# Second layer of an expert network: high and low parts of W2 as one 512-column operand, the halves summed by VectorE

## What was changed

`w2h` and `w2l` become one tensor, in which the high and the low part of each block of 128 hidden rows lie side by side, 512 columns. In `down`, the matmuls of hh by the high part and of hh by the low part are one matmul of 512 columns (`both`); hl by the high part stays a matmul of 256 columns into the left half (`rest`). Each 128-row tile has a bank of its own (6 and 7) in every pair. `y_mm` and `y_added` count tiles. VectorE adds the bias to the left half of the bank and then adds the right half to that sum, for each tile; the second add waits for the first (`y_first`).

```diff
-        w2h = sb("w2h", [P, E, KH, D], F32R)
-        w2l = sb("w2l", [P, E, KH, D], F32R)
+        w2 = sb("w2", [P, E, KH, 2, D], F32R)
+        w2h, w2l = w2[:, :, :, 0, :], w2[:, :, :, 1, :]
...
+        y_first = sem("y_first")
...
-                        low(w_high, PIECES + SB * i + b + 1, w2l[:, bass.ds(e, 1), 2 * k:2 * k + 2, :].rearrange("p a k d -> p (a k d)"), stage[b],
-                            w2h[:, bass.ds(e, 1), 2 * k:2 * k + 2, :].rearrange("p a k d -> p (a k d)").bitcast(F32))
+                        low(w_high, PIECES + SB * i + b + 1, w2l[:, bass.ds(e, 1), 2 * k:2 * k + 2, :].rearrange("p a k d -> p (a k) d"),
+                            stage[b].rearrange("p (k d) -> p k d", k=2),
+                            w2h[:, bass.ds(e, 1), 2 * k:2 * k + 2, :].rearrange("p a k d -> p (a k) d").bitcast(F32))
...
             def down(i, u, e):
                 j, b = UN * i + u, u % 2
-                wait_from(pe, y_added, j - 1)
+
+                def both(n, k):
+                    return nc.tensor.matmul(bank[6 + n], hh[b][:, k * PAIR + n * P:k * PAIR + (n + 1) * P],
+                                            w2[:, bass.ds(e, 1), k, :, :].rearrange("p a w d -> p (a w d)"), start=(k == 0), stop=(k == KH - 1))
+
+                def rest(n, k):
+                    nc.tensor.matmul(bank[6 + n][:, 0:D], hl[b][:, k * PAIR + n * P:k * PAIR + (n + 1) * P],
+                                     w2[:, bass.ds(e, 1), k, 0, :].rearrange("p a d -> p (a d)"), start=False, stop=False)
+
                 for n in range(2):
+                    wait_from(pe, y_added, 2 * (j - 1) + n + 1)
                     for k in range(KH):
                         if n == 0 and k % 2 == 0:
                             pe.wait_ge(hl_ready, 2 * j + k // 2 + 1)
-                        for hs, ws in ((hh[b], w2h), (hh[b], w2l), (hl[b], w2h)):
-                            last = nc.tensor.matmul(bank[6 + b][:, n * D:(n + 1) * D], hs[:, k * PAIR + n * P:k * PAIR + (n + 1) * P],
-                                                    ws[:, bass.ds(e, 1), k, :].rearrange("p a h -> p (a h)"),
-                                                    start=(k == 0 and ws is w2h and hs is hh[b]), stop=(k == KH - 1 and hs is hl[b]))
-                last.then_inc(y_mm, 1)
+                        if k < KH - 1:
+                            both(n, k)
+                            rest(n, k)
+                        else:
+                            rest(n, k)
+                            both(n, k).then_inc(y_mm, 1)
...
             def y_bias(i, u, e):
                 j, b = UN * i + u, u % 2
                 wait_from(dve, y_ready, 2 * (j - 1))
-                dve.wait_ge(y_mm, j + 1)
-                v.tensor_tensor(ysum[b][:, :].rearrange("p (n d) -> p n d", n=2), bank[6 + b].rearrange("p (n d) -> p n d", n=2),
-                                b2all[:, bass.ds(e, 1), :].to_broadcast([P, 2, D]), ALU.add).then_inc(y_added, 1)
+                for n in range(2):
+                    y = ysum[b][:, n * D:(n + 1) * D]
+                    dve.wait_ge(y_mm, 2 * j + n + 1)
+                    v.tensor_tensor(y, bank[6 + n][:, 0:D], b2all[:, bass.ds(e, 1), :].rearrange("p a d -> p (a d)"), ALU.add).then_inc(y_first, 1)
+                    dve.wait_ge(y_first, 2 * j + n + 1)
+                    v.tensor_tensor(y, y, bank[6 + n][:, D:2 * D], ALU.add).then_inc(y_added, 1)
...
-                wait_from(act, y_mm, j - 1)
+                wait_from(act, y_mm, 2 * (j - 1))
                 copy(hh[b][:, half], hact[q][:, :]).then_inc(hh_ready, 1)
...
             def y_scale(i, u):
                 j, b = UN * i + u, u % 2
-                act.wait_ge(y_added, j + 1)
                 act.wait_ge(meta_ready, j + 1)
                 for n in range(2):
+                    act.wait_ge(y_added, 2 * j + n + 1)
                     wait_from(act, y_out[u % YB][n], 16 * (i + u // UN))
```

More of the change, by code:

```diff
@@ L1245, in high2 @@
                         act.wait_ge(stage_in[b], 16 * i + 16 * (PIECES // SB) + 16)
-                        copy(w2h[:, bass.ds(e, 1), 2 * k:2 * k + 2, :].rearrange("p a k d -> p (a k d)"), stage[b]).then_inc(w_high, 1)
+                        copy(w2h[:, bass.ds(e, 1), 2 * k:2 * k + 2, :].rearrange("p a k d -> p (a k) d"), stage[b].rearrange("p (k d) -> p k d", k=2)).then_inc(w_high, 1)
             high2(0, HALF)
```

## What the kernel has to compute

```python
x = x + layernorm(x) @ W                 # W: 256 x 256, scattered from 212500 edges
xn = layernorm(layernorm(x)) * gamma + beta          # 12500 tokens x 256
logits = xn @ Wr + br                                # 8 experts
top_vals, top_idx = top_k(logits, 2); w = softmax(top_vals)
for e in range(8):
    h = gelu(xn @ W1[e] + b1[e])         # 256 -> 512
    y_e = h @ W2[e] + b2[e]              # 512 -> 256
    y = y + y_e * w_full[..., e, None]   # w_full is 0 except for a token's two experts
x = x + y
```

## Where the time went without the edit

| | |
|---|---|
| median of 3 runs | 1062.63 us (1062.45 to 1066.76) |
| profiled execution | 1061.05 us, span of the profile 1059.3 us |
| TensorE busy over the span | 900.6 us (85%) |
| VectorE, ScalarE, GpSimd busy | 753.9 (71%), 633.8 (60%), 627.9 us (59%) |
| mean granted clock of TensorE | 0.92 |
| matmuls of `up` / of `down` | 2520 / 2520 |

### One profiled run, no edit

The page is one execution under the profiler, slowest core; times in us unless marked ns, Lnnn a source line. Parts: engine busy times, 40 slices in busy tenths (PEclk is TensorE's granted clock), DMA queues, the critical chain, the costliest instruction groups (busy, mean ns, idle before and its releaser), DMA issues. The chain is left out here.

```text
span 1059.3 us, 25594 instructions
## 1 busy us (share of the span) xinstructions
PE 900.6 (85%) x6756; PEld 840.9 (79%) x6757; DVE 753.9 (71%) x2315; ACT 633.8 (60%) x1325; POOL 627.9 (59%) x490
## 2 busy tenths in 40 slices
PE   2583889898886029999999999999999999999992
PEld 1123777787775029999999999999999999999992
DVE  6985798999973507777777777777777777777761
ACT  2254666667662006776776776676676676677661
POOL 3664077777777743475565665665666564656653
PEclk9696899889986559999999999999999999999996
DMA  5055376766734533455544644544544554544542
GB/s 159 22 158 168 87 220 200 232 200 221 240 140 159 178 127 76 81 90 86 93 80 79 101 80 81 95 83 81 97 82 81 89 90 80 96 83 81 91 70 30
DMA packets 96231, 121.47 MB, mean 115 GB/s; under 512 B 15256, under 2 KB 73792, under 8 KB 96060
## 3 DMA queue, kind: packets, MB, share of 16 engines
q0 software_dynamic: 39904, 53.56, 29.0%
q1 hardware_dynamic: 55976, 66.58, 21.7%
q10 hardware_dynamic: 308, 0.85, 0.3%
HBM read 51.94 MB, written 69.00 MB: 114 GB/s over the span
## 5 line engine op out<-in xcount | busy, mean ns | idle before, releaser
L578 POOL DMA_INDIRECT out_dram<-ysb,yid x210 | 379.9, 1809 | 285.8 <-ACT ysb L1349 136.0
L749 PE MATMUL psum<-xh,w1s 128*128 128x256 f32 x1680 | 310.9, 285 | 0.0
L749 PEld LDWEIGHTS psum<-xh,w1s 128*128 128x128 f32 x1680 | 257.1, 189 | 0.0
L562 POOL DMA_INDIRECT slots<-arena_z,pos x196 | 191.6, 978 | 89.9 <-issue 59.1
L762 PE MATMUL psum<-w2h,hl 128*128 x840 | 237.5, 283 | 0.0
L762 PE MATMUL psum<-w2l,hh 128*128 x840 | 237.3, 283 | 0.0
L762 PE MATMUL psum<-w2h,hh 128*128 x840 | 237.2, 282 | 0.0
L749 PE MATMUL psum<-xl,w1s 128*128 128x256 f32 x840 | 235.2, 280 | 0.0
L1164 DVE TENSOR_TENSOR hl<-hact,hh 128x512 fp32r<-128x512 f32 x210 | 145.8, 694 | 87.9 <-ACT hh L1211 87.6
L1211 ACT ACTIVATE xh<-psum 128x512 fp32r<-128x512 f32 x105 | 62.7, 597 | 222.2 <-PE psum L736 222.2
L1332 ACT ACTIVATE hact<-psum,b1T 128x256 f32<-128x256 f32 x420 | 174.6, 467 | 14.3 <-PE psum L749 2.8
(11 more groups left out here) (187 smaller groups left out, 1119.9 us busy)
## 6 DMA issues: line engine op xcount, KB each, us to landing
zin<-slots SPq DMA_DIRECT2D x105, 260.0 KB
arena_x<-in_x_dram SPq DMA_DIRECT2D x14, 512.0 KB, 5.7
out_dram<-arena_s SPq DMA_DIRECT2D x14, 512.0 KB, 3.4
arena_z<-in_L_ffn_W_dram SPq DMA_DIRECT2D x24, 256.0 KB, 2.9
arena_x<-in_x_dram SPq DMA_DIRECT2D x13, 384.0 KB, 4.6
out_dram<-arena_s SPq DMA_DIRECT2D x13, 384.0 KB
out_dram<-ysb,yid POOLq DMA_INDIRECT x210, 4.2
slots<-arena_z,pos POOLq DMA_INDIRECT x196
```

The source lines that it names most:

```text
L562: pool.indirect_dma_start(slots[:, :], bass.IndirectOffsetOnAxis(ap=pos[b][0:n, k, s:s + 1], axis=0), zg[b][0:n, s, :], None).then_inc(sen ...
L578: pool.indirect_dma_start(out[:, :], bass.IndirectOffsetOnAxis(ap=yid[u % MB][:, n:n + 1], axis=0), ysb[u % YB][:, n, :], None, compute_op ...
L749: last = nc.tensor.matmul(bank[2 + 2 * b + q][:, m * PAIR:(m + 1) * PAIR], w1s[b][:, w, k, hb * P:(hb + 1) * P], xs[b][:, k * PAIR:(k + 1) ...
```

## Measured

The edit saved 0.91% of the run time.

| | before | after |
|---|---|---|
| median of 5 runs | 1063.19 us (1062.45 to 1066.76) | 1054.78 us (1051.65 to 1056.56) |
| profiled execution, span | 1061.05, 1059.3 us | 1056.56, 1054.8 us |

The change makes the kernel faster: after over before is 0.9909 [0.9882, 0.9936], a median 8.4 us less. That is the direction forecast and inside the range, but less than half of the 18.9 us of the forecast's sum. (A second comparison, among the experiments, gives 0.9932 [0.9905, 0.9958].)

What follows compares the result with a forecast made beforehand. TensorE's matmul slots bound the expert stage; 8 wide and 8 narrow slots replace 24, 0.185 us less a pair, 102 x 0.185 = 18.9 us, giving 1043.7 us on the median's scale. The forecast's own range was 1038.5 to 1048, the overall range 1036.7 to 1056.

Steps and rivals of the forecast that it cites:

- The wide slot: Second layer on TensorE: one 512-column matmul replaces two of 256 and takes 0.216 us, between ends of 0.213 and 0.239.
- rival 1: TensorE slots: the 7 to 13 ns over the stream belongs to each load; wide slot 0.226, 1052 us; chance 0.20.
- rival 2: TensorE slots: the excess belongs to the columns; wide slot 0.239, no gain, 1063 us; chance 0.11.
- this case in between: The chance left for something between the forecast and the rivals: 0.02.
- rival 4: Second layer: a wide slot costs as little as a narrow one, 98 us saved, 965 us; chance 0.01.
- The narrow slot: Second layer on TensorE: the remaining 256-column matmul stays at 0.1196 us and can't fall under 0.111.
- The adds: VectorE after the second layer: four adds of 0.418 us replace one of 0.692, 0.98 more a pair, hidden.
- the ring: Loop through VectorE's adds, ScalarE's scaling and the next gelu: 5.73 us, below the forecast period of 5.95.
- rival 3: Between line 1170 and the next gelu: the ring takes over and is slower, 1079 or 1133 us; chance 0.10.
- The waits of TensorE: New waits inside down() are for sums of the pair before and should find their value there.
- the staging: Staging W2 on ScalarE and GpSimd in two runs of 256: taken as nothing, 0.3 us either way.
- the end: The last three pairs' scatters wait for each other's landing, so their savings count for nothing; 102 of 105 pairs count.

Runs made afterwards that it cites:

- A second comparison: The kernel after, unchanged, run once more on the same chip: 1055.41 us, 0.9932 [0.9905, 0.9958] of before.
- the bursts of 8-column loads: The kernel after with bursts of otherwise unused matmuls added while TensorE waits for the first pair, here f32r with 8-column weight loads; 1051.99 us in one run.
- The third add: The kernel after with a third 128x256 VectorE operation for each tile, a maximum of the sum with itself, waiting for the second add: 1121.02 us in one run.

## Looking back

### Why the prediction was partly right

**The bound and the direction: right.** TensorE's slots set the pace before and after, and the change shortens them.

**The wide slot: the step that failed.** "The nearest row is line 668: the same stream time and the same size of load, 0.216. I take that." The measured slot is 0.232. Line 668 is plain f32, which spends twice as long on a column, and a plain-f32 or bf16 stream shows almost nothing over its columns here while an f32r stream at the 2.4 GHz level does. Line 668 could not show it; the text said so itself under rival 1, yet kept the row as the price. With the excess counted for one block of hh and one tile: before, three slots of 0.1196 against streams of 0.320 are 0.039 over; after, 2.81 / 8 = 0.351 is 0.031 over. One slot fewer took away 0.008, a fifth; four fifths stayed with the same 768 columns. (8 x 0.008 is the 0.06 a pair seen.)

**Rival 1 against rival 2.** Neither alone. Rival 1 wanted 0.226 for a wide slot and 10.7 us, rival 2 0.239 and nothing; the stage gave 0.232 and 6.25. The wide duration of 0.395 lies between the prediction's signs for the two, 0.39 and 0.40, and this case in between had a chance of 0.02. A part of the price goes by the column, as rival 2 says: the bursts of 8-column loads show it (0.117 and 0.232), and the shortest slots fit it, 0.113 for 256 columns and 0.226 for 512 in a row, 0.44 ns a column at both widths. A part goes by the slot, as rival 1 says: 256 columns in a row settle at 0.120, 7 ns above that shortest slot, and 512 in a row don't pay this twice. Counted so, 768 columns are 0.340; the three slots of before lie 0.019 above that and the two of after 0.011, so about half of the 0.039 belongs to the columns and the rest to the slots. This division is argued from those rows, not tested by itself.

The prediction held against rival 2 that the same width took 0.1133 and 0.1196 in two stretches. That was right in that the column isn't all of the price. But 0.1133 was rare in before (two first layers of 105), and the last pair's first layer, which had it there, took (1027.85 - 1025.02) / 24 = 0.118 in after.

The Trainium skill (TensorE: Matmul & The Clock Gate, Back-to-back issue gap) has 131 ns for 512 columns; no slot here agrees, with 0.232 in f32r and 0.216 in bf16, so rival 4 falls.

**The narrow slot: right.** 0.1196 forecast, 0.117 measured.

**The adds: right in size and in what hides them.** 0.42 each and 0.03 before the second; without the second adds the time is the same. VectorE's busy share rose to 83% and not to about 0.9: operations that overlap (line 1160 ends at 806.35, the first add starts at 806.23) are counted once. The third add confirms the ring: 6.63 less two extra adds and their waits, 2 x 0.45, is 5.73, just the prediction's figure, in three pairs of four. What the prediction left out is the fourth: 6.83 less 0.90 is 5.93 there. Both are under the real period of 6.08. With the forecast's period of 5.95 only 0.02 us would have been left in every fourth pair, so by this reckoning an f32r stream without its loss would soon have met rival 3's mechanism.

**The waits of TensorE, the staging and the end: right.** 0.6 us of waits in all, nothing from the staging (1.0001 without the wide matmul), and the end chain starts from pair 101's scatter: 1042.37 - 1021.39 = 20.98 to the last pair's first scatter, 1047.09 - 1026.10 = 20.99 before.

### What to carry to other kernels

A price borrowed from the nearest row must share what could be limiting, not only the length of the stream: a format that streams at another rate can hide a loss. A slot read from a single stretch can be one of several, as the 0.1133 was. A few dozen matmuls of the real format and width, run where TensorE is idle anyway, would have given 0.23 instead of 0.216. Joining two matmuls on one stationary block saves only what a slot costs beyond its columns, and where load and stream overlap that is small: 8 ns in 359 here. Three more instructions a period can hide on an engine that is then 83% busy, but what counts is the ring they lie in: here it had 0.35 us left in three pairs of four and 0.15 in the fourth.

### What the hardware showed that was not expected

f32r at the 2.4 GHz level costs 0.44 to 0.47 ns a column here, over a stream of 0.417: 0.113 to 0.120 for 256 columns, 0.226 to 0.236 for 512. Zeros took the same, and with the other engines idle the 8-column burst cost no less. The same instruction can take 0.113 or 0.118, in one execution by turns; what selects is open. At the 1.2 GHz level 256 columns took 0.214, one column a tick, with no loss. At the 2.4 GHz level bf16 (0.110 and 0.216) and plain f32 (0.216 for 256) lose 3 ns a matmul at most. What they have in common is that each reads fewer bytes in a given time than f32r at full clock; that a limit on reading causes the loss is argued from this, not shown.
